# A new order of weight and mask transfers, and new engine orders that follow from it, in an eight-layer transformer kernel

### Which function is being tuned?

```python
x = x + L0_xattn(layernorm(x), ctx)             # 16 heads
x = x + L0_ffn(layernorm(x))                    # picks one of 8 low-rank experts
x = x + L1_xattn(layernorm(x), ctx, itok)       # 16 latent heads, window mask from itok
x = x + L1_ffn(layernorm(x))                    # causal attention and a mixture of 8 experts
x = x + L2_xattn(layernorm(x), ctx, mask_bk0)   # one head, key mask
x = x + L2_ffn(layernorm(x))                    # binarised weight
x = x + L3_xattn(layernorm(x), ctx, mask_if1)   # 32 heads, causal and padding mask
x = x + L3_ffn(layernorm(x))                    # two ternarised weights

def binarize_weight(w):                         # L2_ffn
    alpha = mean(abs(w), axis=1, keepdims=True)
    return where(w >= 0, 1.0, -1.0) * alpha
def ternarize_weight(w):                        # L3_ffn, w_fc and w_proj
    abs_mean = maximum(mean(abs(w)), 1e-5)
    thr = 0.7 * abs_mean
    return where(w > thr, 1.0, where(w < -thr, -1.0, 0.0)) * abs_mean
# L1_xattn: keys k with qs - 8 <= k <= qs are kept, qs = itok[b, query]
```

### What does the change do?

Three things are changed together. The transfers are issued in another order: `w1k` ahead of `w1`, `const` ahead of `qr`, then the L2 weight, `w1o`, the ternary weights `w3f` and `w1f`, then the causal tile and the three mask inputs, and behind them `w3`, `wm` and `ctx`. The four order lists are set anew. `WARM` has 21 matmuls of ones instead of 30. The steps themselves are not touched. Of the lists only the parts that differ most are shown; the rest are swaps of neighbours.

```diff
-            for name, tile in (("w1", w1), ("w1k", w1k), ("w1q", w1q)):
+            for name, tile in (("w1k", w1k), ("w1", w1), ("w1q", w1q)):
                 sp.dma_start(tile[:, :], A[name]).then_inc(loaded[name], 16)
+            sp.dma_start(const[:, FIRST:], A["const"][:, FIRST:]).then_inc(loaded["const"], 16)
             sp.dma_start(heads(w_query[0:QC, :], H1)[:, :, KVC:P], heads(A["qr"], H1)).then_inc(loaded["qr"], 16)
-            sp.dma_start(const[:, FIRST:], A["const"][:, FIRST:]).then_inc(loaded["const"], 16)
+            for name, tile in (("w2f", w2f_rows), ("w1o", w1o), ("w3f", w3f), ("w1f", w1f)):
+                sp.dma_start(tile[:, :], A[name]).then_inc(loaded[name], 16)
             sp.dma_start(causal[:, :], A["causal"]).then_inc(loaded["causal"], 16)
             sp.dma_start(seg_i[:, :], A["seg"]).then_inc(masks_loaded, 16)
             sp.dma_start(keep_i[:, :], A["keep"].partition_broadcast(P)).then_inc(masks_loaded, 16)
             sp.dma_start(pad_i[:, :], A["pad"].partition_broadcast(P)).then_inc(masks_loaded, 16)
-            for name, tile in (("w1o", w1o), ("w1f", w1f), ("w2f", w2f_rows), ("wm", wm)):
+            for name, tile in (("w3", w3), ("wm", wm)):
                 sp.dma_start(tile[:, :], A[name]).then_inc(loaded[name], 16)
             for s in range(STREAMS):
                 sp.dma_start(cx[s][:, 0:WIDTH], A["ctx"][s]).then_inc(cx_loaded[s], 16)
-            for name, tile in (("w3", w3), ("w3f", w3f)):
-                sp.dma_start(tile[:, :], A[name]).then_inc(loaded[name], 16)

-WARM = {('0 zT', 0): 9, ('0 ref', 0): 1, ('0 k', 0): 3, ('0f sel', 0): 1, ('1 zT', 0): 3, ('1 q', 0, 0): 2,
-        ('0f mod', 1): 2, ('1 zT', 1): 3, ('2 t', 1, 0): 2, ('3 s', 0, 0): 1, ('3 s', 1, 0): 2, ('3f zT', 1): 1}
+WARM = {('0 zT', 0): 9, ('0 ref', 0): 1, ('0 k', 0): 3, ('1 zT', 0): 2, ('2 s', 1, 0): 1, ('3 s', 0, 0): 2,
+        ('3 s', 1, 0): 2, ('3f zT', 1): 1}
```

VectorE, from the end of the L0 attention to the scores of L1 attention:

```diff
-    ('prep c sel',), ('0 s', 1, 0), ('masks', 1), ('0 s', 1, 1), ('0 ao', 0, 0), ('0f ask', 0), ('0f z', 0),
-    ('0f gate', 0), ('0f pick', 0), ('1 k', 0), ('0 ao', 1, 0), ('prep c dq',), ('0f ask', 1), ('1 ask', 0),
-    ('prep 2',), ('0f z', 1), ('1 qc', 0), ('0f gate', 1), ('1 k', 1), ('0f pick', 1), ('1 q', 0, 0), ('1 ask', 1),
-    ('prep ln',), ('masks', 0), ('ctx mean', 0), ('1 qc', 1), ('1 q', 0, 1), ('1 q', 1, 0), ('1 q', 1, 1),
-    ('ctx mean', 1), ('prep sums',), ('prep 3', 0), ('1 s', 0, 0), ('1 s', 0, 1), ('1 p', 0, 0), ('1 p', 0, 1),
-    ('1 s', 1, 0), ('prep c in',), ('prep 3', 1), ('1 s', 1, 1), ('1 p', 1, 0), ('1 p', 1, 1), ('1f ask', 0),
+    ('0 s', 1, 0), ('prep c sel',), ('0 s', 1, 1), ('0 ao', 0, 0), ('0f ask', 0), ('prep 2',), ('0f z', 0),
+    ('0f gate', 0), ('0f pick', 0), ('1 k', 0), ('0 ao', 1, 0), ('prep c dq',), ('1 ask', 0), ('0f ask', 1),
+    ('1 qc', 0), ('prep ln',), ('0f z', 1), ('0f gate', 1), ('1 k', 1), ('0f pick', 1), ('1 q', 0, 0),
+    ('prep sums',), ('1 ask', 1), ('ctx mean', 0), ('1 q', 0, 1), ('1 qc', 1), ('prep c in',), ('prep 3', 0),
+    ('1 q', 1, 0), ('1 q', 1, 1), ('1 s', 0, 0), ('ctx mean', 1), ('1 s', 0, 1), ('1 p', 0, 0), ('1 p', 0, 1),
+    ('1 s', 1, 0), ('prep 3', 1), ('1 s', 1, 1), ('1 p', 1, 0), ('1 p', 1, 1), ('1f ask', 0), ('1f z', 0),
```

The `masks` steps of VectorE (one small reduction each) go behind the L1 feed-forward. ScalarE and GpSimd over the same stretch:

```diff
-    ('1 qT', 0, 0), ('1 q', 1, 0), ('1 q', 1, 1),
-    ('prep sums',), ('1 qT', 0, 1), ('1 qT', 1, 0), ('prep out', 0), ('1 qT', 1, 1), ('1 s', 0, 0), ('1 s', 0, 1),
+    ('1 zT', 0), ('1 kv', 1), ('0f zT', 1), ('1 r', 0), ('prep sums',), ('1 k', 1), ('0f gate', 1), ('1 q', 0, 0),
+    ('0f y', 1), ('0f onehot', 1), ('1 q', 0, 1), ('prep out', 0), ('1 zT', 1), ('1 qT', 0, 0), ('1 r', 1),
...
-    ('0 ask', 0), ('0 ask', 1), ('0 z', 0), ('0 z', 1), ('0 ref rows', 0), ('prep sel',), ('masks', 1),
-    ('0f ask', 0), ('0 ref rows', 1), ('0f ask', 1), ('1 ask', 0), ('masks', 0), ('1 ask', 1), ('1 p', 0, 0),
+    ('0 ask', 0), ('0 ask', 1), ('0 z', 0), ('0 ref rows', 0), ('prep sel',), ('0f ask', 0), ('0 z', 1),
+    ('0 ref rows', 1), ('1 ask', 0), ('0f ask', 1), ('masks', 1), ('1 ask', 1), ('masks', 0), ('1 p', 0, 0),
```

More of the change, by code:

```diff
@@ L115 @@
 DVE_ORDER = [
[16 rows of a table removed]
[10 rows of a table added]
+    ('masks', 0), ('1f gate', 0, 1), ('1f router', 1), ('1f route', 1), ('1f gate', 1, 0), ('1f gate', 1, 1),
[5 rows of a table added]
 ]
 ACT_ORDER = [
[10 rows of a table removed]
[10 rows of a table added]
     ('1f qk', 1), ('1f t', 0, 0), ('1f t', 0, 1), ('1f av', 0, 0), ('1f t', 1, 0), ('3 v', 0), ('1f t', 1, 1),
     ('1f o', 0), ('1f av', 1, 0), ('1f res', 0), ('1f h', 0), ('1f o', 1), ('1f router', 0), ('1f res', 1),
[3 rows of a table removed]
[3 rows of a table added]
     ('3 k', 1), ('3 t', 0, 0), ('3 zT', 1), ('3 t', 0, 1), ('3 r', 1), ('3 av', 0, 0), ('3 t', 0, 2), ('3 t', 0, 3),
```

### Where does the old version spend its time?

One profiled execution on the slowest core, in us unless ns is written; L12 is line 12 of the kernel. 1 busy time (PEld: TensorE's weight loads), 2 busy tenths in 40 slices (PEclk: granted clock), 3 DMA queues, 4 the chain that ended last, 5 costly groups with the idle time before them and its releaser, 6 DMA issues.

```text
span 187.6 us, 3841 instructions; the slowest of 8 cores (184.6 to 187.6 us)
## 1 busy us (share of the span) xinstructions
PE 172.9 (92%) x1302; PEld 131.7 (70%) x1302; DVE 121.3 (65%) x544; ACT 91.8 (49%) x229; POOL 61.0 (32%) x96
## 2 busy tenths in 40 slices
PE   7499999889899999999998999999998989999894
PEld 7398979776466879584775775455777657696793
DVE  1036647699998899971397726748736697873541
ACT  3024767652246897876344653323325254674220
POOL 4015154028110008090081622200003399882200
PEclk9979999999999999999999999999999999999999
DMA  6899999999930000000000000000000000000001
GB/s 92 230 239 289 134 279 318 361 318 286 348 154 0 3 2 0 0 3 0 0 0 5 0 2 3 0 0 0 0 0 3 0 2 3 0 5 0 3 0 56
DMA packets 5891, 14.73 MB, mean 78 GB/s; under 512 B 2288, under 2 KB 4080, under 8 KB 5360
## 3 DMA queue, kind: packets, MB, share of 16 engines
q1 hardware_dynamic: 5728, 14.41, 27.5%
q10 hardware_dynamic: 144, 0.07, 0.2%
HBM read 14.22 MB, written 0.26 MB: 77 GB/s over the span
## 4 chain that ended last, share of the span: by engine, by line
PE 61%; DVE 18%; ACT 7%; POOL 4%; issue 4%; DMA 4%; SPq 0%; DVEq 0%; ACTq 0%
PE general_psum L1130 12%; PE score_psum L1145 8%; PE general_psum L1145 6%; PE general_psum L1137 6%; POOL prob_rows L530 4%; DVE prob_rows L816 4%; PE general_psum L1496 4%; DMA w<-in_w 4%; PE general_psum L1561 4%; PE general_psum L1416 3%; PE general_psum L1389 2%; PE score_psum L1137 2%; PE score_psum L1357 2%; PE score_psum L1329 2%; PE score_psum L1477 2%
## 5 line engine op out<-in xcount | busy, mean ns | idle before, releaser
L476 POOL TENSOR_TENSOR rstd<-var_eps,minus_half 128x1 f32<-128x1 f32 (+1 forms) x18 | 10.5, 583 | 61.5 <-DVE var_eps L768 61.4
L1130 PE MATMUL general_psum<-const,prob_rows 128*128 128x128 f32 x194 | 26.9, 277 | 1.7 <-POOL prob_rows L530 1.0
L530 POOL TENSOR_TENSOR prob_rows<-prob_rows,peak 128x512 f32<-128x512 f32 x24 | 24.2, 1040 | 7.3 <-DVE peak L816 7.3
L1130 PEld LDWEIGHTS general_psum<-const,prob_rows 128*128 128x128 f32 x194 | 21.4, 141 | 6.4 <-POOL prob_rows L530 4.2
L816 DVE CUSTOM_DVE_ANT_0 prob_rows<-score_psum,mask 128x128 f32<-128x128 f32 x96 | 20.9, 286 | 3.1 <-PE score_psum L1357 2.6
L655 ACT ACTIVATE probs<-general_psum 128x512 f32<-128x512 f32 x28 | 15.6, 599 | 6.8 <-PE general_psum L1130 6.3
L538 POOL TENSOR_TENSOR prob_rows<-prob_rows,inverse 128x512 f32<-128x512 f32 x8 | 8.1, 1038 | 22.3 <-DVE inverse L939 22.3
L1145 PE MATMUL score_psum<-wm,zT 128*128 128x512 f32 x32 | 14.4, 592 | 0.0
L562 ACT ACTIVATE big<-general_psum 128x512 f32<-128x512 f32 x16 | 9.2, 595 | 8.7 <-PE general_psum L1130 7.2
L562 ACT ACTIVATE zT<-general_psum 128x256 f32<-128x256 f32 x16 | 5.9, 383 | 15.2 <-PE general_psum L1130 15.1
L639 ACT ACTIVATE prob_rows<-prob_rows,peak 128x128 f32<-128x128 f32 x34 | 10.5, 390 | 1.9 <-DVE peak L816 1.8
(11 more groups left out here) (260 smaller groups left out, 371.2 us busy)
## 6 DMA issues: line engine op xcount, KB each, us to landing
wm<-in_wm SPq DMA_DIRECT2D x1, 3072.0 KB, 25.3
w1o<-in_w1o SPq DMA_DIRECT2D x1, 2560.0 KB, 14.5
w1q<-in_w1q SPq DMA_DIRECT2D x1, 1280.0 KB, 11.7
w3f<-in_w3f SPq DMA_DIRECT2D x1, 1280.0 KB, 29.6
w1f<-in_w1f SPq DMA_DIRECT2D x1, 842.0 KB, 16.0
w<-in_w SPq DMA_DIRECT2D x1, 832.0 KB, 26.5
w<-in_w SPq DMA_DIRECT2D x3, 256.0 KB, 7.2
w_query<-in_qr SPq DMA_DIRECT2D x1, 384.0 KB, 13.0
```

Source lines behind the costliest of these rows:

```text
L476: G.tensor_tensor(rstd[s][:, 0:n], var_eps[s][:, 0:n], minus_half[:, 0:n], ALU.pow).then_inc(power_out[s], 1)
L530: G.tensor_tensor(part, part, spread(top[:, a * 4:a * 4 + 4], P), ALU.subtract).then_inc(rows_lowered[s], 1)
L1130: ins = T.transpose(bank[:, b * P:b * P + P], source[:, b * P:b * P + P], ident)
```

### How long did it take before?

| | before |
|---|---|
| median of 3 runs | 190.38 us (190.3 to 190.54) |
| profiled execution, its own time | 189.38 us |
| span of the profiled core | 187.6 us |
| spans of the 8 cores | 184.6 to 187.6 us |
| TensorE busy | 172.9 us (92%) |
| VectorE busy | 121.3 us (65%) |
| ScalarE busy | 91.8 us (49%) |
| GpSimd busy | 61.0 us (32%) |

### What happened to the run time?

Change in run time: -1.3%.

The changed kernel takes 188.1 us in the median of 4 runs (187.63 to 188.45), the kernel before 190.46 us; the ratio is 0.9867 with a 95% interval of 0.984 to 0.9895, so 2.4 to 2.5 us are gained. In a few of the runs behind this document the cores of one die had a lower clock and took longer; they are left out of every time and ratio.

What follows compares the result with a forecast made beforehand. It took VectorE's small operations to bound 40 to 62 us, with two weight steps on the chain. 1.5 plus 1.3 less 0.5 us gave 2.3 us off 190.4: 188.1 us, range 186.3 to 190.1.

Steps and rivals of the forecast that it cites:

- The binarising leaves the chain: 1.5 us: VectorE's 2.2 us binarising at 42.38 us moves into slack before 40 us; about 0.7 us still delays stream 0's gate.
- The ternary sums leave ScalarE's end of the chain: 1.3 us: ScalarE's 2.7 us of sums at 58.85 us move to about 46 us, where it idles; perhaps half comes through.
- TensorE isn't what ends last from 40 to 62 us: From 40 to 62 us both streams hang on VectorE's rows of small operations, though TensorE is 92% busy overall.
- Fewer matmuls of ones save nothing themselves: On TensorE, the matmuls of ones only fill waits, so having fewer of them brings no gain of its own.
- The weights land at 21 and 33 us, the masks near 41: New transfer order: binarised weight near 21 us, ternary weights near 33, both before their steps; masks near 41, used from 62.
- GpSimd stands at late masks: Strongest opposing case: GpSimd waits for late masks before stream 1's norm; 3 us gives 191.2 us; slower overall 11%.
- Transfers as what allows it: The new transfer order lands the binarised and ternary weights early enough for their steps on VectorE and ScalarE to move earlier.
- New waits from the reordering: 0.5 us against the change: The reordered engine lists bring new waits, taking some 0.5 us off the gain.
- From 80 us on nothing moves: From 80 us to the end, nothing of weight moves.

### Why the time fell by 2.5 us, and where the prediction's reasons failed

**The main cause.** Real work of TensorE was put into a wait that matmuls of ones had filled. The 8 matmuls that fold the first half of the L1 output weights take 1.95 us. Before, they ran at 59.6 us; in the changed kernel they run at 51.9 us, while VectorE works through stream 1's routing, and the next step of TensorE begins at most 0.2 us later for them (8.4 us after the first query matmul, 8.2 us without them, as medians over the cores). Put back late in the changed kernel, with the five matmuls of ones, they made the time from the first scores to the last output step 2.0 us longer (162.7 to 164.7 us) and the fastest core 1.9 us (181.9 to 183.8 us). The whole change gained 2.5 us on the first measure (165.2 to 162.7).

Two limits belong to this. The time of the slowest core doesn't resolve the placement: 188.1 and 188.8 us, with ratios to the kernel before of 0.987 and 0.988 (0.978 to 0.998), as it hangs more on the start. And the 2.0 us hold in the new orders only. With the late placement the stretch from the first latent queries to the first scores was 18.4 us, longer than the 17.7 us of the kernel before, since the transpose of `x` that ends this wait came 8.2 us after the first query matmul rather than 6.9 us. Put forward in orders that were otherwise mostly old, the same matmuls made the kernel slower, 192.2 against 190.2 us. The other 0.5 us of the gain are the balance of several stretches and were not isolated.

The second condition is ScalarE's sums of the ternary weights. Before, they ran from 58.85 to 61.60 us, right beside the fold (59.57 to 61.52 us), and the matmul of the sums, at 61.65 us, stood ahead of stream 0's scores. Each hid the other. With the sums alone moved nothing was gained, as the fold still filled the time; with the fold alone moved TensorE would have waited for the sums. The first is measured, the second is read from the trace and no run tried it.

Forecast was 188.1 us, and 188.1 us was measured. That the figures agree is luck: the two terms of the sum that made the gain brought nothing when tried alone.

- *The binarising leaves the chain: 1.5 us.* This failed. In its new place it is on the chain as well, ahead of stream 0's gate at 33.2 to 35.4 us. Moved early alone, on top of new transfers and masks, it took the kernel from 189.86 to 190.28 us and the fastest core from 184.2 to 184.8 us. VectorE had 6.9 of 20 us free before 40 us, but 5.4 of them before 33.2 us, and in the changed kernel the step can't begin before that: it waits for its scratch tile, which holds the query weights until TensorE has folded them.
- *The ternary sums leave ScalarE's end of the chain: 1.3 us.* This failed as a term of its own. Moved early alone they gave nothing, 189.79 against 189.86 us. A 2.7 us entry in the chain of waits isn't a price: TensorE was occupied with its own matmuls to 0.1 us before the end of those sums, so taking them away gave 0 us. What the forecast had missed is that the fold had to leave with them.
- *TensorE isn't what ends last from 40 to 62 us.* This is where the error began. TensorE was 11.29 of 12 us busy in the second half, but some of that was matmuls of ones. Counted without them it had waits early in the stretch and none of note from 52 to 62 us, so that the question was which real work could change sides. The diff showed that move, and I passed over it.
- *Fewer matmuls of ones save nothing themselves.* Right, and too mild: with the change's table of ones alone the kernel before became slower, 191.7 against 190.6 us. TensorE's granted clock fell, on one core to 0.50 from 50 to 54 us (a mean of 0.79 over 50 to 62 us), and the mean clock was under 0.995 in 60 of 72 core executions against 46 of 136. In the changed kernel, with real work in that wait, no core of the profiled execution was below 1.00 between 20 and 120 us. The Trainium skill, "TensorE: Matmul & The Clock Gate", Part 1, says that the low clock is the default and activity releases it, at 1.2 and 2.4 GHz; the trace agrees, a one-hot product of 0.70 us at full clock took 1.22 us after waits of 0.90 and 0.66 us without ones.
- *The weights land at 21 and 33 us, the masks near 41.* The order was right, the weights were 4 us later (24.8 and 37.3 us), the masks on time (the last at 41.4 us). All came ahead of their use. The forecast counted 4.2 and 8.3 MB up to the two weights; their sizes and those ahead of them add up to 4.7 and 8.6 MB, and by the throughput of the slices some 5.6 and 9.5 MB had been moved when they landed, so transfers issued behind them took a part.
- *GpSimd stands at late masks.* It didn't: masks of stream 1 were begun at 44.5 us, 3 us after the last input had landed.
- *Transfers as what allows it.* Right in kind: with the old transfers under the new orders one run took 204.3 us, with ScalarE waiting 15.0 us for the L2 weight on one core. With new transfers and only the masks moved the kernel took 189.86 us (ratio 0.9971, 0.9946 to 0.9996).
- *New waits from the reordering: 0.5 us against the change.* They were real but not a term of their own: TensorE waits 1.08 us for stream 1's one-hot rows after the change, 0.49 us before, ahead of the slot that the real work fills.
- *From 80 us on nothing moves.* Nearly: +0.3 us from `'1 out'` to `'1f gu'`, -0.4 us from `'1f moe'` to `'3f h'`.

### What carries over to other kernels?

Before reading a matrix engine's busy share, take out what fills waits without being needed; a filler marks a wait, and the first question to any reordering is whether independent real work can take its place. An entry in the chain of waits is not what its removal brings: look at what else would end at nearly the same time, and move it alone to know. Where two pieces of work end together, as the fold and the sums did within 0.2 us, moving either alone may gain nothing. Such a move needs all at once: the early landing of what it reads, the other engines' orders behind it (moved without them it turned into waits of 0.76 and 2.16 us), and enough work left in the wait to keep the clock (taking ones out alone cost 0.6%).

### What did the runs show of the hardware that was not expected?

- With the change's table of matmuls of ones (21 instead of 30, two of them placed elsewhere) and nothing else changed the kernel was 0.6% slower (ratio 1.0016 to 1.0106). The granted clock goes with it: from the first latent queries to the first scores the three cores at clock 1.00 took 17.7 us as before, the five at 0.84 to 0.92 took 18.8 to 20.0 us.
- The cores of one execution differ by 4.4 us in span (181.8 to 186.2 us after the change) though all do the same work; nearly all of it is there before the first scores, which start at 12.0 to 16.4 us. A change of 1 to 2 us is better read from one step to another on all cores than from the slowest core's span.
- On GpSimd one comparison of the mask, 128 x 128, took 0.75 us for stream 1 and 1.94 us for stream 0, where VectorE ran a 1.55 us operation on 128 x 1280 elements at the same time. VectorE's operation kept its 1.55 us. That it is what held GpSimd up is argued from this overlap alone. GpSimd's timeline of the changed kernel at both places, and VectorE's operation beside the second:

```profile
47.75 0.75 POOL L512 TENSOR_SCALAR below<-const,seg_lo 128x128 f32<-128x128 f32 x1
...
58.87 1.94 POOL L512 TENSOR_SCALAR below<-const,seg_lo 128x128 f32<-128x128 f32 x1
...
58.66 1.55 DVE L868 SCALAR_TENSOR_TENSOR w3f<-w3f,ternary,w1q 128x1280 f32<-128x1280 f32 x1
```
